# Row statistics moved into the edge stage, deeper buffers, and the PSUM banks of a layer divided anew

## What was changed

The row statistics of x (mean and reciprocal deviation of 100,352 rows) are worked out in `first_sums`, 4 blocks of 1,024 rows a body, and kept in SBUF; `first_mlp` reads them. `first_sums` gathers four bodies ahead into four buffers, which lie in space of the flags' tile. `first_mlp` loads six blocks ahead into eight buffers, and now loads the flags, body by body. In a layer, the edges' turned input and their second product share banks 6 and 7 with the first product; the node products use banks 4 and 5 and banks 0 and 1 in turn. The last step of a node body becomes a multiplication by a broadcast and a later addition. The first gathers of the layers wait for their own cleared buffer only.

```diff
+BN = P * NB
+BLK = FULL + 1
+PER = -(-BLK // BODIES)
...
-        PS = [ctx.enter_context(nc.psum_tensor(f"bank{i}", [P, 512], fp32)) for i in range(4)]
+        means = sb("means", [P, BLK * NB])
+        rstds = sb("rstds", [P, BLK * NB])
...
+        PS01 = ctx.enter_context(nc.psum_tensor("banks01", [P, 1024], fp32))
+        PS = [PS01[:, 0:512], PS01[:, 512:1024]] + [ctx.enter_context(nc.psum_tensor(f"bank{i}", [P, 512], fp32)) for i in (2, 3)]
...
-        G = sb("fs_G", [P, 2, ET, F])
+        at = v["ZEROS"] + PER * NB * F + BLK * NB * 6
+        G = flags[:, at:at + 4 * ET * F].rearrange("p (w k f) -> p w k f", w=4, k=ET)
...
                                  ea_d[bass.ds(lo, GRP), :].rearrange("(k p) f -> p k f", p=P)).then_inc(ea_in[b.u], 16)
 
+            def load_rows(b):
+                for h in (0, 1):
+                    sp.wait_ge(s[f"seen{h}"], b.prev)
+                    for q, tile, n in node_tiles(b, h):
+                        sp.dma_start(XS[0:n, q], x[bass.ds(tile * BN, n * NB), :].rearrange("(p g) f -> p g f", g=NB)).then_inc(xs_in[q], 16)
+
...
-            staged(sp, BODIES, (1, load), (0, store_e))
...
+            staged(sp, BODIES, (1, load), (0, load_rows), (0, store_e))
...
-            fv = flag_d.rearrange("(o a b c) -> o a b c", o=1, a=2, c=GRP)
-            for a in (0, 1):
-                sp.dma_start(flags[a * F:(a + 1) * F, :].rearrange("p (b c) -> p b c", c=GRP),
-                             fv[:, a, :, :].to_broadcast([F, BODIES, GRP])).then_inc(flags_in, 16)
...
-                wait_apart(pool, passed, (s["act_in"], b.older), (s["copied"], b.now))
+                wait_apart(pool, passed, (s["act_in"], b.oldest), (s["copied"], b.now))
...
-                    pool.indirect_dma_start(out=G[:, b.u, k, :], out_offset=None, in_=x,
...
+                    pool.indirect_dma_start(out=G[:, b.w, k, :], out_offset=None, in_=x,
...
-            steps = [(3, next_idx), (2, ready), (0, ready_to_add)]
+            steps = [(4, ready), (0, ready_to_add)]
...
-                steps += [(0, add_one(k)), (0, add_one(k + 1)), (2, gather_one(k)), (2, gather_one(k + 1)), (0, landed(k)), (0, landed(k + 1))]
-            staged(pool, BODIES, *steps, (0, all_added))
+                steps += [(0, add_one(k)), (0, add_one(k + 1)), (4, gather_one(k)), (4, gather_one(k + 1)), (0, landed(k)), (0, landed(k + 1))]
+            staged(pool, BODIES, *steps, (0, all_added), (5, next_idx))
...
+            act.wait_ge(ns_var, 1)
+            nc.scalar.activation(xm2[:], xdf[:], ACT.Ln, bias=epsc[:, 0:1]).then_inc(ns_log, 1)
+            act.wait_ge(ns_log, 1)
+            nc.scalar.activation(rstds[:], xm2[:], ACT.Exp, scale=-0.5).then_inc(ns_log, 1)
+            act.wait_ge(ns_log, 2)
...
+            def node_stats(h):
+
+                def step(b):
+                    for q, tile, n in node_tiles(b, h):
+                        dve.wait_ge(xs_in[q], b.value("xs_in", (b.i + 1) * 16))
+                        at = tile * NB
+                        for g in range(NB):
+                            nc.vector.bn_stats(xst[0:n, bass.ds(at + g, 1), :].rearrange("p o c -> p (o c)"), XS[0:n, q, g, :])
+                    dve.drain()
+                    dve.sem_inc(s[f"seen{h}"], 1)
+                return step
+
+            def front_add(b):
...
-                norm_stats(nc, dve, t, s, b, G[:, b.u], 0, ET).then_inc(s["stats"], 1)
...
+                dve.wait_ge(gathered[b.w], b.in4(8))
+                norm_stats(nc, dve, t, s, b, G[:, b.w], 0, ET).then_inc(s["stats"], 1)
...
-            staged(dve, BODIES, (1, front), (0, find(0)), (0, find(1)), (0, find(2)), (1, passed_tiles))
+            staged(dve, BODIES, (1, front), (0, node_stats(0)), (1, front_add), (0, find(0)), (0, find(1)), (0, node_stats(1)), (0, find(2)), (1, passed_tiles))
...
+            nc.vector.tensor_tensor(means[:], xst[:, :, 1], xst[:, :, 4], ALU.add)
+            nc.vector.tensor_tensor(xdf[:], xst[:, :, 1], xst[:, :, 4], ALU.subtract)
+            link(nc.vector.tensor_tensor(xm2[:], xst[:, :, 2], xst[:, :, 5], ALU.add))
+            link(nc.vector.scalar_tensor_tensor(xdf[:], xdf[:], 0.25, xdf[:], ALU.mult, ALU.mult))
+            nc.vector.scalar_tensor_tensor(xdf[:], xm2[:], 1.0 / F, xdf[:], ALU.mult, ALU.add).then_inc(ns_var, 1)
...
+                sp.wait_ge(s["sum_set"], b.eighth)
+                sp.dma_start(X[0:n, b.x], x[r, :].rearrange("(p g) f -> p g f", g=NB)).then_inc(x_in[b.x], 16)
+                sp.dma_start(A[0:n, b.x], agg_d[r, :].rearrange("(p g) f -> p g f", g=NB)).then_inc(x_in[b.x], 16)
...
+            def load_flags(b):
+
+                if b.c % 4:
+                    return
+                body = b.j * (b.turn // 4) + b.c // 4
+                of = flag_d.rearrange("(o a b c) -> o a b c", o=1, a=2, c=GRP)
+                for a in (0, 1):
+                    sp.dma_start(flags[a * F:(a + 1) * F, bass.ds(body * GRP, GRP)],
+                                 of[:, a, bass.ds(body, 1), :].rearrange("o b c -> o (b c)").to_broadcast([F, GRP])).then_inc(flags_in, 16)
...
+            staged(sp, BLK, (6, load), (1, load_flags), (0, store), turn=8)
...
-                dve.wait_ge(x_in[b.w], b.in4(2))
-                norm_stats(nc, dve, t, s, b, X[:, b.w], 0, NB, n).then_inc(s["stats"], 1)
-                norm_moments(nc, dve, t, s, b, NB, n)
-                nc.vector.scalar_tensor_tensor(t["ctr"][0:n], over(t["tw"][0:n], F), -0.5, X[0:n, b.w], ALU.mult, ALU.add).then_inc(s["centred"], 1)
...
+                dve.wait_ge(x_in[b.x], b.in8(2))
+                mean = means[0:n, bass.ds(b.i * NB, NB)]
+                nc.vector.scalar_tensor_tensor(ctr[0:n], over(mean, F), -0.5, X[0:n, b.x], ALU.mult, ALU.add).then_inc(s["centred"], 1)
...
-                nc.vector.scalar_tensor_tensor(H[0:n], t["ctr"][0:n], 0.0, over(t["rs"][0:n], F), ALU.max, ALU.mult).then_inc(s["act_in"], 1)
+                nc.vector.scalar_tensor_tensor(H[0:n], ctr[0:n], 0.0, over(rstds[0:n, bass.ds(b.i * NB, NB)], F), ALU.max, ALU.mult).then_inc(s["act_in"], 1)
...
+            staged(dve, BLK, (2, front), (2, relu_norm), (2, add_sums), (0, back), turn=8)
...
+            staged(act, BLK, (1, turned), (0, out_turned), (1, back), turn=8)
...
-        IN, MLP, BACK_DST, BACK_SRC, NODE0, NODE1 = PS
-        NODE, NODES = (NODE0, NODE1), v["PS45"]
+        BACK_DST, BACK_SRC = PS[2:4]
+        MLP, IN = PS2[:, 0:GRP], PS2[:, GRP:2 * GRP]
+        NODES = v["PS45"], v["PS01"]
+        N_CROSS, N_IN, N_COEF, N_OUT = PS[4], PS[5], PS[0], PS[1]
...
-                wait_apart(pool, passed, (s["idx"], b.now), (xd_out[b.w], b.in4()))
+                wait_apart(pool, passed, (s["idx"], b.now), (xd_out[b.w], b.in4()), (rows_clear, b.w + 1))
...
-                pe.wait_ge(s["xt"], b.now)
-                pe.wait_ge(s["hb"], b.prev)
+                pe.wait_ge(s["xdt"], b.now)
+                pe.wait_ge(s["msg"], b.prev)
...
-                pe.wait_ge(sn["cf"], b.prev)
+                pe.wait_ge(sn[f"sq{PAIRS - 2}"], b.prev)
...
-                    pe.wait_ge(sn["t"], b.now)
-                    if q:
-                        pe.wait_ge(sn[f"sq{q - 1}"], b.now)
+                    if q == 0:
+                        pe.wait_ge(sn["t"], b.now)
+                        pe.wait_ge(sn["cf"], b.prev)
+                    elif q == 1:
+                        pe.wait_ge(sn["out"], b.older)
                     else:
-                        pe.wait_ge(sn["out"], b.of(-2))
+                        pe.wait_ge(sn[f"sq{q - 2}"], b.now)
                     for a in (0, 1):
-                        last = nc.tensor.matmul(NODE[a][0:CP, 0:LEAD], TT[a * F:(a + 1) * F, b.w, q * CP:(q + 1) * CP],
+                        last = nc.tensor.matmul(NODES[q % 2][0:CP, a * GRP:a * GRP + LEAD], TT[a * F:(a + 1) * F, b.w, q * CP:(q + 1) * CP],
                                                 rhs[a * F:(a + 1) * F, :], start=True, stop=True)
...
-                pe.wait_ge(sn[f"sq{PAIRS - 1}"], b.now)
+                pe.wait_ge(sn[f"sq{PAIRS - 2}"], b.now)
...
-                    nc.scalar.activation(SQ[:, q % 2], NODES[0:CP, :].rearrange("p (a c) -> p a c", a=2)[:, :, 0:LEAD],
+                    nc.scalar.activation(SQ[:, q % 2], NODES[q % 2][0:CP, :].rearrange("p (a c) -> p a c", a=2)[:, :, 0:LEAD],
...
-            nc.vector.memset(X1[:], 0.0)
...
+            for w in range(4):
+                nc.vector.memset(X1[:, w], 0.0).then_inc(rows_clear, 1)
...
-            dve.wait_ge(v["flags_in"], 32)
...
+            dve.wait_ge(v["flags_in"], 16 * 2 * BODIES)
...
-                for g in range(NB):
-                    last = nc.vector.scalar_tensor_tensor(ON[0:CP, b.u, g, :], NODE0[0:CP, g * F:(g + 1) * F], AL[:, b.u, g:g + 1],
-                                                          XN[:, b.w, g, :], ALU.mult, ALU.add)
-                last.then_inc(sn["out"], 1)
```

(63 more changed lines are left out.)

64 lines of the change are left out of this document (28 added, 36 removed).

## The computation

```python
h = relu(layernorm(x))
x = x + (relu((segment_sum(h[src], dst) + h) @ W1 + b1) @ W2 + b2)      # first network
h = relu(layernorm(x))
for l in range(5):
    m = leaky(h @ W1[l] + b1[l]) @ W2[l] + b2[l]
    e = leaky(edge_attr @ We1[l] + be1[l]) @ We2[l] + be2[l]
    agg = segment_sum(m[src] * e * dot_scale[l], dst)
    h = layernorm(h + agg * res_w[l]) * ln_g[l] + ln_b[l]
return x + h
```

## The kernel as it stood

| | before |
|---|---|
| median time of three runs | 3941.35 us |
| profiled execution, its own time | 3942.17 us |
| its span in the profile | 3940.6 us |
| TensorE busy | 2497.5 us, 63% |
| VectorE (DVE) busy | 2540.3 us, 64% |
| ScalarE (ACT) busy | 2047.0 us, 52% |
| GpSimd (POOL) busy | 2059.2 us, 52% |
| data moved | 421.30 MB, 107 GB/s in the mean |

### Its profile

One profiled execution on the slowest core, in us unless ns is written; L12 is line 12 of the kernel. 1 busy time (PEld: TensorE's weight loads), 2 busy tenths in 40 slices (PEclk: granted clock), 3 DMA queues, 4 the chain that ended last, 5 costly groups with the idle time before them and its releaser, 6 DMA issues.

```text
span 3940.6 us, 56700 instructions
## 1 busy us (share of the span) xinstructions
PE 2497.5 (63%) x11786; PEld 1268.6 (32%) x11786; DVE 2540.3 (64%) x10962; ACT 2047.0 (52%) x5418; POOL 2059.2 (52%) x2017
## 2 busy tenths in 40 slices
PE   3677777717777457777667775777757777323332
PEld 3343434412222123333333442434424433111111
DVE  3444444418999567878678885888858888323232
ACT  0322222205666368888757774777747777322221
POOL 2577778720000277777154552545534553577776
PEclk9988888859999767777789997899879999666665
DMA  7444444354555323433233333233323333221210
GB/s 295 123 93 85 95 83 93 77 111 153 171 173 175 132 85 110 125 115 120 100 95 113 107 107 92 81 115 114 99 75 112 104 111 90 84 64 56 65 57 24
DMA packets 267872, 421.30 MB, mean 107 GB/s; under 512 B 109621, under 2 KB 120217, under 8 KB 265410
## 3 DMA queue, kind: packets, MB, share of 16 engines
q1 hardware_dynamic: 173862, 349.69, 27.3%
q0 software_dynamic: 80000, 36.56, 6.7%
q10 hardware_dynamic: 13808, 33.23, 2.2%
HBM read 242.38 MB, written 202.86 MB: 113 GB/s over the span
## 4 chain that ended last, share of the span: by engine, by line
PE 19%; DVE 16%; ACT 14%; issue 10%; POOL 3%; DMA 3%; DVEq 0%; ACTq 0%; POOLq 0%; SPq 0%
PE bank L1581 4%; PE banks L1625 3%; PE bank L1583 3%; ACT ly_NS L1728 2%; ACT ly_NS L1720 2%; ACT ly_SQ L1749 2%; DVE ly_t_st L1858 2%; DVE ly_ON L1932 2%; DVE ly_WT L1904 2%; ACT ly_HB L1690 2%; POOL ly_ST L1518 2%; PE banks L1574 2%; ACT ly_ST L1707 2%; DMA ly_ST<-st_d,ly_gi 2%; PE banks L1634 1%
## 5 line engine op out<-in xcount | busy, mean ns | idle before, releaser
L1518 POOL DMA_INDIRECT ly_ST<-st_d,ly_gi x800 | 862.1, 1078 | 663.8 <-DMA ly_ST<-st_d 343.6
L1625 PE MATMUL banks<-rhs,ly_TT 64*125 64x320 f32 x1600 | 387.3, 560 | 294.4 <-ACT ly_SQ L1749 269.7
L1505 POOL DMA_INDIRECT ly_X<-x_d,ly_gi x400 | 410.6, 1027 | 120.5 <-issue 120.2
L829 POOL DMA_INDIRECT agg_d<-fs_sums,fs_addi x200 | 328.1, 1640 | 194.2 <-DMA agg_d<-fs_sums,fs_addi 76.9
L1904 DVE TENSOR_REDUCE ly_WT<-ly_SQ 125x10 f32<-125x640 f32 x400 | 325.3, 813 | 107.1 <-ACT ly_SQ L1749 105.4
L1555 PE MATMUL bank<-ident,ly_ST 128*128 128x128 f32 x500 | 91.0, 312 | 352.8 <-DMA ly_ST<-st_d,ly_gi 328.7
L1858 DVE BATCH_NORM_STATS2 ly_t_st<-bank 128x6 f32<-128x64 f32 x1000 | 142.4, 215 | 250.5 <-PE bank L1604 250.4
L1625 PEld LDWEIGHTS banks<-rhs,ly_TT 64*125 64x125 f32 x1600 | 148.0, 212 | 481.5 <-issue 479.0
L1749 ACT ACTIVATE ly_SQ<-banks 125x640 f32<-125x640 f32 x400 | 277.7, 694 | 25.8 <-PE banks L1625 16.9
L1498 POOL COPY ly_gi<-srci 128x8 int32 (+1 forms) x25 | 5.1, 203 | 488.8 <-DVE ly_SS L1794 488.7
L835 POOL DMA_INDIRECT fs_G<-in_x_dram,fs_gi x200 | 220.5, 1102 | 61.6 <-issue 50.8
(11 more groups left out here) (346 smaller groups left out, 6599.5 us busy)
## 6 DMA issues: line engine op xcount, KB each, us to landing
ly_ST<-st_d SPq DMA_DIRECT2D x100, 512.0 KB, 5.6
st_d<-ly_NS SPq DMA_DIRECT2D x77, 512.0 KB, 6.3
e_d<-fs_E SPq DMA_DIRECT2D x125, 256.0 KB, 2.1
ly_E<-e_d SPq DMA_DIRECT2D x125, 256.0 KB, 8.3
st_d<-ly_NS SPq DMA_DIRECT2D x25, 1024.0 KB, 7.6
out_dram<-ly_ON SPq DMA_DIRECT2D x102, 250.0 KB
x_d<-fm_Y SPq DMA_DIRECT2D x99, 256.0 KB, 2.0
agg_d<-flags ACTq DMA_DIRECT2D x16, 1566.5 KB
```

The costliest lines, as they stand in the source:

```text
L829: pool.indirect_dma_start(out=agg_d, out_offset=bass.IndirectOffsetOnAxis(ap=addi[:, b.u, k:k + 1], axis=0), in_=sums[:, b.u, k, :], in_of ...
L1505: pool.indirect_dma_start(out=X1[:, b.w, k, :], out_offset=None, in_=x1_d, in_offset=bass.IndirectOffsetOnAxis(ap=gi[:, b.w, k:k + 1], axi ...
L1518: pool.indirect_dma_start(out=ST[:, b.w, k, :], out_offset=None, in_=st_rows, in_offset=bass.IndirectOffsetOnAxis(ap=gi[:, b.w, k:k + 1], ...
L1625: last = nc.tensor.matmul(NODE[a][0:CP, 0:LEAD], TT[a * F:(a + 1) * F, b.w, q * CP:(q + 1) * CP], rhs[a * F:(a + 1) * F, :], start=True, s ...
```

## On the chip

New time over old: 0.9417, so faster.

The changed kernel takes 3715.49 us (median of 4 runs, 3705.45 to 3720.06), the kernel before beside it 3943.93 us: a ratio of 0.9417, with a 95% interval of 0.9392 to 0.9441. The profiled execution has a span of 3718.3 us, against 3940.6 us.

A forecast was written before the change was run, and what follows sets the result against it. VectorE was taken to bound the nodes, GpSimd the edges and last layer, no engine the middle layers. 3941 - 108 (nodes) + 15 (edges) - 25 (gap, gathers) - 88 (layers) = 3735 us; predicted 3730, range 3630 to 3840.

The forecast's parts named there:

- the largest term: First network over the nodes: without statistics VectorE's limit passes to TensorE, 1.1 us less per block, 98 blocks, 108 us gained.
- The edges: Statistics reappear there, about 110 us with waits and 25 MB of loads, mostly hidden behind GpSimd's additions; 15 us charged.
- a gap of 60 us between the parts: Between edges and nodes: loses the broadcast of the flags; 25 us gained together with the layers' earlier first gathers.
- earlier gathers in the layers: Start of the layers: first gathers start earlier, counted within the 25 us gained with the gap between edges and nodes.
- The layers: Fewer waits for squares and a two-pass output step: 1 us for each of 75 bodies, half in the first layer, 88 us.
- The step that failed: Middle layers: TensorE waits 86 us of 600 for squares before rewriting node banks, 2.6 us a body; 1 us gain taken.
- half of a middle layer's gain: First layer: each body gains half of the 1 us taken for a middle-layer body, within the 88 us.
- The last layer: Last layer: bound by GpSimd, so its time stays.
- The way to the other side: Edge sums delayed 10 us in each of 25 bodies, 250 us; layers no shorter: about 4060 us. Chance of slower 0.06.

## Afterwards

### Why the prediction was right, and where its reasons were not

The time was foreseen at 3730 us and came out at 3715 us. Two causes are shown for most of it. The nodes gained 121.5 us because VectorE no longer works out statistics there, as foreseen. Layers 2 to 4 gained 82.2 us, mostly through a shorter loop of VectorE, which no longer waits for its code, and through a pause of TensorE that lies elsewhere; neither was foreseen. So the largest term was right in size and reason, and that the others fit as well as they do is partly luck.

**The nodes, the largest part: right.** The forecast said that VectorE sets the pace of a block of 1,024 nodes, that without the statistics TensorE does, and that 98 blocks gain 108 us. Measured: 121.5 us (466.1 to 344.6 us). TensorE is busy 94% of this part now, at 1.00 of its clock. With the statistics worked out there again and the deeper loads kept, VectorE was busy 95%, the part took 458.0 us and the whole 3829.74 us, so the cause is VectorE's work and not the loads. The term was small by 13 us: a block went from 4.57 to 3.38 us (first and last transposition 443.7 us apart before, 327.9 us after, 97 blocks), where 4.5 and 3.4 were assumed, and the first block starts 6.0 us sooner after the part opens (12.6 to 6.6 us).

**The edges: the sum fits, the places were wrong.** The forecast charged 15 us for statistics and loads among the edges and credited 25 us to a gap of 60 us between the parts and to earlier gathers in the layers. The gap was read wrongly: ten additions ran in it, and from the last addition to the next part it is 15.3 us before and 16.1 us after. The flags' cost lay inside the edges: two transfers of 3.2 MB held back one addition by 33.41 us. Loading the flags later, and nothing else, ended the edges 35.5 us earlier. All else that was moved there cost 19.3 us; of statistics, loads and gathers none was measured by itself. The layers' first gather starts no earlier (11.8 us after the part opens before, 11.9 us after).

**The layers: right in size (88 us foreseen, 90.3 us measured), wrong in the reason for most of it.** The step that failed is that TensorE waits 86 of 600 us for the squares, 2.6 us a body, and that the change saves 1 us of them in each body. With each pair of node products made to wait again for the squares of the pair just before it, and the rest of the change kept, layers 2 to 4 lost only 6.8 of their 82.2 us, which is no more than equal parts of two kernels differ by. What gained there is shown by four kernels:

- VectorE's loop over four bodies became 24 instructions shorter through the output step in two passes (305 for 329 in the built program), and with that a gap of 2.8 us (33.5 us / 12) at the turn of the loop vanished. Six semaphore increments a body that nobody reads, which make the loop as long as before, brought back all 12 gaps and 47.0 us in layers 2 to 4, and with them 63 transfers of 8 KB of instructions; the output step put back to eight pieces cost 48.0 us there. Put alone into the kernel before, the step in two passes gained 33.1 us there.
- With that step in place, one added wait ahead of the first edge product, on the old banks, gained 39.4 us in layers 2 to 4 (1372.7 to 1333.3 us). TensorE's pauses then lie elsewhere, and the second edge product runs 1.12 and 1.08 us where it ran 2.07 and 1.44 us. The new division of the banks forces this wait, since turned input and first product share a pair of banks. In the changed kernel the second product takes more than 2.5 us in 1 of 75 bodies, before it did in 46, and VectorE waits 0.3 us in all for it in these layers, before it waited 44.3 us.
- The pairs that take turns pay in layer 1, to which the forecast gave half of a middle layer's gain: there the added wait alone costs 29.5 us, and making the pairs wait for each other again 34.8 us. Layer 1 as a whole gained 8.1 us, hardly more than equal parts differ by.

In the order in which the parts were put into the kernel before, the 82.2 us of layers 2 to 4 are 33.1 (output step), 39.4 (place of the pauses) and 9.7 us (the rest, of which no cause is shown). The parts depend on one another: with the new banks the output step is worth 48.0 us.

**What the rows had shown.** The chain of waits of the kernel before held pieces called "issue" of 2.8 to 3.3 us in these layers, 68 to 72 us apart, which is about four bodies of 17 us; and the first half of the second edge product took about 2.0 us in 46 of the 75 bodies, where 1.12 us is possible. The forecast used neither. It priced the longest wait of TensorE, though VectorE was the busier engine, and did not ask what VectorE's own waits ended in.

**The last layer** was said to stay and lost 5.7 us. The added wait is not shown to be the cause: the kernel before with the new output step alone, without that wait, took 577.2 us there against 572.9 us, and the changed kernel, which has the wait, took 574.5 us with eight pieces and 578.6 us without. The cause of these few us stays open.

**The way to the other side** (edges 250 us slower, layers no shorter) did not come: the edges ended 16.2 us earlier, and all that was added there cost 19.3 us.

### What to carry to other kernels

Read the idle rows of the busiest engine first, the ones called "issue" too. Here a gap that came back once a turn of a loop was a wait for code, and 24 instructions fewer were worth more than the busy time that they took. Ask of a slow instruction on the path at which clock it ran before making its wait shorter: here a pause put in another place gained 39.4 us in layers 2 to 4, and taking out the wait for the squares no more than 6.8 us. It holds for one loop and not for the next: the same wait cost 29.5 us in layer 1. A large transfer that nobody waits for yet should not be started beside small ones that are waited for one by one; here it cost about 33 us.

### What the hardware showed that was not expected

- VectorE stood idle 2.7 to 3.4 us in the mean (32.1 to 40.4 us in 12 gaps) at the turn of a loop of 329 or 333 instructions, twelve times in three layers, and not once there in a loop of 305. In layer 1 the loop is longer (414 instructions before, 390 after), and there the before and the after have the gap alike (10.4 and 10.2 us in four turns). In layers 2 to 4 the kernels with the gaps move 101 packets of 8 KB of instructions and those without 38. The Trainium skill, page "Runtime: NRT & Kernel Launch", section "Instruction fetch mechanics", says that a taken branch whose target lies outside the two blocks of instructions held has to fetch it by DMA first. The trace agrees in the place of the gap, in the transfer that starts 2.3 us before VectorE goes on, and in that more code alone brings both; whether length or the place of the loop in the blocks decides, no run here shows.
- TensorE's granted clock fell again and again in the middle layers of both kernels, and where TensorE's pauses lay decided whether it fell and which instructions met the fall. In the kernel before, pauses of 1.44 and 1.13 us stood ahead of a second edge product at a mean clock of 0.68. With the output step in two passes and one wait more on the old banks, the clock stayed at 1.00 from 2200 to 2260 us, against 0.89 without the wait. In the changed kernel the second product has 1.00, and in the body shown the transpositions that follow later have 0.50, that is 1.2 of 2.4 GHz; 0.90 is the mean over a body in both. There the fall moved and did not go, and it was not free: VectorE's wait for one of these transpositions grew from 9.6 to 32.3 us in layers 2 to 4. The Trainium skill, page "TensorE: Matmul & The Clock Gate", section "Loop structure matters more than you think", says that whether matmuls stay at the high clock "is determined by your loop nest"; this case agrees, with 0.89 and 1.00 for the place of one wait. Windows of the kernel before (the second edge product; a body), with start and end, length, busy time of PE, PEld, DVE, ACT and POOL (instructions), granted clock, DMA share and GB/s:

```profile
2355.04:2358.00 2.96, 2.96 (x8) 0.69 (x6) 1.67 (x4) 1.22 (x3) 2.25 (x3) 0.68 0.16 56
...
2340.00:2357.00 17.00, 13.27 (x65) 6.81 (x64) 14.91 (x65) 12.96 (x38) 7.27 (x9) 0.90 0.36 111
```

Of the kernel after (the second edge product; transpositions; a body):

```profile
2352.60:2354.80 2.20, 2.13 (x6) 0.50 (x6) 1.94 (x7) 1.52 (x5) 1.13 (x2) 1.00 0.58 222
2359.40:2362.00 2.60, 2.60 (x13) 2.59 (x13) 2.24 (x11) 2.60 (x10) 2.00 (x2) 0.50 0.04 6
2349.45:2365.81 16.36, 13.18 (x65) 8.01 (x65) 14.76 (x60) 12.89 (x39) 9.19 (x9) 0.90 0.40 121
```

VectorE's wait for the transposition in layers 2 to 4 (total us, times, longest), before and after:

```profile
DVE ly_t_st L1858 <- PE bank L1604: 9.6, 31, 0.5
...
DVE ly_t_st L1918 <- PE bank L1661: 32.3, 56, 0.8
```

- Two transfers of 3.2 MB held up one addition of rows on another queue: it was issued at 798.24 us, and the next could start only at 833.30 us, where an addition lands after 3.2 us in the median. With the transfers moved to a later part, the wait at that place was 2.62 us.
